# Attention and ternary feed-forward block: front end rebuilt, both batches side by side before the feed-forward, ternary weights on ScalarE, row additions by accumulating transfers

## The edit

Loads: wq, wk and the first half of batch 0's transposed x come as one tensor in two transfers; weights are laid out by partition on the host; small constants are packed into one tensor and come, with the bias row and the bo and b2 rows, over ScalarE's queue. The q/k bias comes as one row, TensorE spreads it over the partitions with a row of ones, and ScalarE copies it out. TensorE does all eight q/k tiles first and then takes the two batches' attention products in turn, all before the first feed-forward matmul. Each batch's last maximum is subtracted by VectorE, the others by GpSimd. The ternary weights are two ScalarE passes (scale and add 12582912, which rounds; subtract it and take the sign) in place of sign on ScalarE and compare-multiply on VectorE. bo and b2 are added to the residual by accumulating DMAs from GpSimd's queue instead of by GpSimd. Epsilon goes into the variance through three constant columns next to the statistics, so the operation that added it is gone. The second feed-forward product uses banks 0, 1, 6, 7 for both batches.

```diff
-        WARM = 7
+        WARM, BIAS = 6, 7
         QK = [(0, 1, 2, 3), (4, 5, 6, 7)]
-        G = (0, 6)
-        KV = (1, 7)
+        G = (0, 4)
+        KV = (1, 5)
         M = [(KV[b], G[b]) for b in range(NB)]
-        QT = [(2, 3), (0, 1)]
-        O = [(4, 5), (6, 7)]
-        GAMMA = (6, 2)
+        QT = [(2, 3), (6, 7)]
+        O = QT
+        GAMMA = (3, 7)
         XT = [(0, 1), (6, 7)]
         F1 = (2, 3, 4, 5)
-        F2 = [(0, 1, 5, 0), (6, 7, 1, 2)]
-        s_w = {n: sem(f"s_{n}") for n in ("wq0", "wq1", "wk", "bqk", "wv", "ident", "mask", "bv", "bo", "wo", "w1_0", "w1_1", "w2_0", "w2_1", "b1", "b2")}
+        F2 = (0, 1, 6, 7)
...
         def high_by_dve(b, f):
-            return f % 2 if b == 1 else 0
+            return f % 2
         def low_by_pool(b, f):
-            return int(f % 2 == 1 and f < NF - 1 or (b, f) == (0, NF - 2))
+            return int(f % 2 == 1 and f < NF - 1)
...
-                load(wqk[:, c, 0:D], wqk_src[:, c, 0:D], s_w[f"wq{c}"])
-                load(xt[0][:, c, 0:S // 2], xt_src[0][:, c, 0:S // 2], s_xt[c])
-            load(wqk[:, :, D:2 * D], wqk_src[:, :, D:2 * D], s_w["wk"])
-            load(xt[0][:, :, S // 2:S], xt_src[0][:, :, S // 2:S], s_xt_rest)
-            load(bqk_rows[:, :], bqk.to_broadcast([P, 2 * D]), s_w["bqk"])
-            load(xt[1][:, :, :], xt_src[1], s_xt_second)
-            for c in range(2):
-                load(w1[:, c, :], w1_src[:, c, :], s_w[f"w1_{c}"])
+                load(lead_sb[:, c, :], lead[:, c, :], s_lead[c])
+            load(xt_rest[:, :, :], x_rest, s_xt_rest)
+            load(xt_second[:, :, :], x_second, s_xt_second)
+            load(w1[:, 0, :], w1_t[:, 0, :], s_w["w1_0"])
             load(xs[0][:, :, :], x[0].rearrange("(p j) c -> p j c", j=NJ), s_x[0])
-            load(wv[:, :, :], wv_t.rearrange("(c p) n -> p c n", p=P), s_w["wv"])
-            load(bv_col[:, :], bv, s_w["bv"])
-            load(mask[:, :], mask_c, s_w["mask"])
-            load(ident[:, :], ident_c, s_w["ident"])
+            load(w1[:, 1, :], w1_t[:, 1, :], s_w["w1_1"])
+            load(wvo[:, :, :, :], wvo_t, s_w["wvo"])
+            for half in range(2):
+                rows = slice(half * NF // 2, (half + 1) * NF // 2)
+                load(w2[:, rows, :], w2_t[:, rows, :], s_w[f"w2_{half}"])
             load(xs[1][:, :, :], x[1].rearrange("(p j) c -> p j c", j=NJ), s_x[1])
...
+            def qk_part(b, j, c):
+                if b == 1 and j == NJ - 1 and c == 0:
+                    pe.wait_ge(bias_ready, 1)
+                part = mm(ps[:, QK[b][j], :], x_cols(b, j, c), lead_sb[:, c, 0:2 * D], c == 0, c == ND - 1)
+                if c == ND - 1:
+                    part.then_inc(qk_done, 1)
...
             def q_transpose(b):
-                pe.wait_ge(s_w["ident"], 16)
-                if b == 0:
-                    pe.wait_ge(qk_added, NJ)
-                else:
-                    pe.wait_ge(x1lo_ready, ND * b)
+                pe.wait_ge(s_w["consts"], 16)
+                pe.wait_ge(w_scaled, b + 1)
...
                         if part is x1_hi:
-                            if n == 0:
-                                pe.wait_ge(thr_done, 4)
-                                pe.wait_ge(r1_done, 2)
+                            if n < 2:
+                                pe.wait_ge(r1_done, n + 1)
                             if b == 0 and f % (NF // 2) == 0:
                                 pe.wait_ge(w_quant, 1 + f // (NF // 2))
                             if n >= NH:
                                 pe.wait_ge(h_ready, n - NH + 1)
-                            if F1[n % NH] in F2[0][:NJ - 1] and NF <= n < NF + NH:
-                                pe.wait_ge(r2_done, NJ - 1)
...
             def ffn2(b, j, chunks=range(NF)):
-                if b == 0 and j == 0 and chunks[0] == 0:
+                if b == 0:
                     pe.wait_ge(w_quant, 4)
-                    pe.wait_ge(qt_ready, NB * ND)
-                if b == 0 and j == NJ - 1:
-                    pe.wait_ge(r2_done, 1)
-                if b == 1 and j == 0:
-                    pe.wait_ge(x1lo_ready, NB * ND)
-                if b == 1 and j >= 2:
-                    pe.wait_ge(r2_done, NJ)
+                    pe.wait_ge(x1lo_ready, j + 1)
+                else:
+                    pe.wait_ge(r2_done, j + 1)
                 for f in chunks:
                     if j == 0:
                         pe.wait_ge(hlo_ready[low_by_pool(b, f)], up_to(low_by_pool, low_by_pool(b, f), b, f, NF))
                     for part in (h_hi, h_lo):
-                        last = mm(ps[:, F2[b][j], 0:D], part[b][:, f, j * P:(j + 1) * P], w2q[:, f, :],
+                        last = mm(ps[:, F2[j], 0:D], part[b][:, f, j * P:(j + 1) * P], w2q[:, f, :],
                                   f == 0 and part is h_hi, f == NF - 1 and part is h_lo)
...
+            pe.wait_ge(s_w["bqk"], 16)
+            mm(ps[:, BIAS, :], ones[0:1, :], bqk_row[:, :], True, True).then_inc(bias_done, 1)
+            for c in range(ND):
+                pe.wait_ge(s_lead[c], 16)
+                for j in range(NJ // 2):
+                    qk_part(0, j, c)
+            pe.wait_ge(s_xt_rest, 16)
+            for j in range(NJ // 2, NJ):
                 for c in range(ND):
-                    if half.start == 0:
-                        pe.wait_ge(s_w[f"wq{c}"], 16)
-                        pe.wait_ge(s_xt[c], 16)
-                    else:
-                        pe.wait_ge(s_w["wk"], 16)
-                    last = qk_part(0, 0, c, half)
-            last.then_inc(qk_done, 1)
-            for j in range(1, NJ):
-                if j == NJ // 2:
-                    pe.wait_ge(s_xt_rest, 16)
-                for c in range(ND):
-                    last = qk_part(0, j, c)
-                last.then_inc(qk_done, 1)
-            def qk_second(j, c, cols=slice(0, 2 * D)):
-                if j == 0 and c == 0:
-                    pe.wait_ge(s_xt_second, 16)
-                part = qk_part(1, j, c, cols)
-                if c == ND - 1 and cols.stop == 2 * D:
-                    part.then_inc(qk_done, 1)
+                    qk_part(0, j, c)
+            pe.wait_ge(s_xt_second, 16)
             for j in range(NJ - 1):
                 for c in range(ND):
-                    qk_second(j, c)
-            g_half(0, 0, range(1))
+                    qk_part(1, j, c)
             k_total(0)
-            g_half(0, 0, range(1, NJ))
+            for c in range(ND):
+                qk_part(1, NJ - 1, c)
+            weight_total(0)
+            g_half(0, 0)
             g_half(0, 1)
-            for c in range(ND):
-                qk_second(NJ - 1, c, slice(0, D))
+            g_half(1, 0)
             kv_product(0)
+            k_total(1)
+            g_half(1, 1)
             q_transpose(0)
-            weight_total(0)
-            qk_second(NJ - 1, 0, slice(D, 2 * D))
             m_product(0)
-            qk_second(NJ - 1, 1, slice(D, 2 * D))
+            weight_total(1)
+            kv_product(1)
             o_product(0)
-            g_half(1, 0)
-            k_total(1)
-            weight_total(1)
-            g_half(1, 1)
+            q_transpose(1)
+            m_product(1)
+            o_product(1)
             x1_transpose(0)
-            kv_product(1)
             ffn1(0, (0, 1))
             for f in range(2, NF):
                 ffn1(0, (f,))
-                if f == 2:
-                    m_product(1)
-                if f == 4:
-                    q_transpose(1)
-                if f == 6:
-                    o_product(1)
             for chunks in (range(NF - 2), range(NF - 2, NF)):
                 ffn2(0, 0, chunks)
                 ffn2(0, 1, chunks)
-            ffn2(0, 2, range(2))
             x1_transpose(1)
-            ffn2(0, 2, range(2, NF))
+            ffn2(0, 2)
...
         @block.scalar
         def _(act):
+            act.dma_start(bqk_row[:, :], bqk).then_inc(s_w["bqk"], 16)
+            act.dma_start(const_cols[:, :], consts).then_inc(s_w["consts"], 16)
+            act.dma_start(bo_b2_rows[:, :, :].rearrange("p a d -> p (a d)"), bo_b2.to_broadcast([P, 2 * D])).then_inc(s_w["bo_b2"], 16)
             def exp_tile(b, j):
-                by = shifted_by_pool(b, j)
-                act.wait_ge(qk_shift[by], up_to(shifted_by_pool, by, b, j, NJ))
+                if j == NJ - 1:
+                    act.wait_ge(qk_shift[1], b + 1)
+                else:
+                    act.wait_ge(qk_shift[0], (NJ - 1) * b + j + 1)
                 nc.scalar.activation(qk_exp[b][:, j, :], qk_pre[:, j, :], ACT.Exp).then_inc(exp_done, 1)
-            def half_of(i, c):
+            def sums(i, c):
                 w, wq = ((w1, w1q), (w2, w2q))[i]
                 half = slice(c * w.shape[1] // 2, (c + 1) * w.shape[1] // 2)
-                return w[:, half, :], wq[:, half, :]
-            def signs(i, c):
-                w, wq = half_of(i, c)
```

(211 more changed lines are left out.)

181 lines of the change are left out of this document (76 added, 105 removed).

## What the kernel has to compute

```python
_kernel_exp = lambda x: jnp.exp(x - jnp.max(x, axis=-1, keepdims=True))     # max over the 16 channels of a head
q, k, v = proj(Wq, bq), proj(Wk, bk), proj(Wv, bv)                          # x @ W.T + b, split in heads
q_kern, k_kern = _kernel_exp(q), _kernel_exp(k)
kv = jnp.einsum('bhsd,bhse->bhde', k_kern, v)
k_sum = jnp.sum(k_kern, axis=2)
denom = jnp.einsum('bhqd,bhd->bhq', q_kern, k_sum) + 1e-06
y = jnp.einsum('bhqd,bhde->bhqe', q_kern, kv) / denom[..., None]
x = _layernorm(x + (y @ Wo.T + bo))

_quantize = lambda W: jnp.clip(jnp.round(W / (jnp.mean(jnp.abs(W)) + 1e-5)), -1.0, 1.0)
h = jax.nn.relu(x @ _quantize(W1).T + b1)
x = _layernorm(x + (h @ _quantize(W2).T + b2))
```

## Where the time went without the edit

| | |
|---|---|
| timed, three runs | 92.39, 95.05, 91.72 us (median 92.39) |
| profiled execution, slowest core's span | 93.8 us (cores 87.4 to 93.8) |
| busy PE, PEld | 81.9 us (87%), 65.7 us (70%) |
| busy DVE, ACT, POOL | 67.8 us (72%), 44.3 us (47%), 42.7 us (46%) |
| chain that ended last | PE 48%, DVE 16%, POOL 12%, issue 9%, DMA 8% |
| feed-forward on PE | 47.56 to about 87 us |
| granted TensorE clock, mean of the core | 0.838 on the profiled core, 0.915 to 0.969 on six others |

### Its profile

How to read it: one execution, slowest core, us unless ns; L and a number is a source line. 1 busy time by engine, 2 the same in 40 slices (tenths; PEclk the granted TensorE clock), 3 DMA queues, 4 the chain that set the end, 5 groups by cost and what they waited for, 6 DMA issues and landing times.

```text
span 93.8 us, 1115 instructions; the slowest of 8 cores (87.4 to 93.8 us)
## 1 busy us (share of the span) xinstructions
PE 81.9 (87%) x372; PEld 65.7 (70%) x372; DVE 67.8 (72%) x128; ACT 44.3 (47%) x76; POOL 42.7 (46%) x48
## 2 busy tenths in 40 slices
PE   5758999928999999999579999999999999999900
PEld 5625444315787778887468898889998889999800
DVE  0000299998999985869999999986568688975560
ACT  5000026992815474253408989436044989422220
POOL 1000004288319008869990551873943955044330
PEclk9999999986588888888888888888888888888888
DMA  1699999999720000000000000000000000006211
GB/s 48 97 246 163 259 335 350 242 234 279 189 52 0 0 7 0 3 0 0 0 0 0 0 0 3 7 0 0 0 3 0 0 0 0 0 7 247 86 59 56
DMA packets 5302, 6.97 MB, mean 74 GB/s; under 512 B 816, under 2 KB 4272, under 8 KB 5296
## 3 DMA queue, kind: packets, MB, share of 16 engines
q1 hardware_dynamic: 5296, 6.90, 27.6%
HBM read 5.85 MB, written 1.05 MB: 73 GB/s over the span
## 4 chain that ended last, share of the span: by engine, by line
PE 48%; DVE 16%; POOL 12%; issue 9%; DMA 8%; SPq 3%; POOLq 1%; DVEq 0%
PE ps L253 46%; DMA bqk_rows<-bqk 8%; POOL k_tok L787 5%; DVE w1q L651 4%; DVE xs L682 3%; DVE qk_max L580 3%; POOL xs L790 3%; SPq L208 3%; DVE qk_pre L575 3%; POOL qk_pre L774 2%; DVE qk_pre L584 1%; POOL rstd L813 1%; PE ps L333 1%; PE ps L302 1%; POOLq L41 1%
## 5 line engine op out<-in xcount | busy, mean ns | idle before, releaser
L253 PE MATMUL ps<-wqk,xt 128*128 128x512 f32 (+1 forms) x40 | 16.0, 541 | 1.9 <-DMA xt<-x_t 1.6
L253 PE MATMUL ps<-w2q,h_hi 128*128 128x256 f32 x64 | 17.3, 306 | 0.0
L253 PE MATMUL ps<-w2q,h_lo 128*128 128x256 f32 x64 | 17.2, 305 | 0.0
L774 POOL TENSOR_TENSOR qk_pre<-qk_pre,qk_max 128x512 f32<-128x512 f32 x5 | 5.3, 1058 | 21.4 <-DVE qk_max L580 21.4
L253 PEld LDWEIGHTS ps<-w2q,h_hi 128*128 128x128 f32 x64 | 14.1, 220 | 0.1
L253 PEld LDWEIGHTS ps<-w2q,h_lo 128*128 128x128 f32 x64 | 14.1, 220 | 0.1
L575 DVE TENSOR_TENSOR qk_pre<-ps,bqk_rows 128x512 f32<-128x512 f32 x8 | 5.5, 684 | 11.6 <-DMA bqk_rows<-bqk 11.2
L821 POOL TENSOR_TENSOR h_lo<-h_full,h_hi 128x512 fp32r<-128x512 f32 x7 | 10.2, 1454 | 8.1 <-ACT h_full L521 6.1
L253 PEld LDWEIGHTS ps<-wqk,xt 128*128 128x128 f32 x40 | 7.7, 202 | 8.7 <-issue 5.8
L253 PE MATMUL ps<-x_hi,w1q 128*128 128x512 f32 x32 | 11.5, 454 | 1.7 <-DVE thr L640 1.7
L520 ACT ACTIVATE h_hi<-ps,b_col 128x512 fp32r<-128x512 f32 x12 | 8.4, 703 | 9.3 <-PE ps L253 9.2
(11 more groups left out here) (65 smaller groups left out, 132.2 us busy)
## 6 DMA issues: line engine op xcount, KB each, us to landing
w<-w_t SPq DMA_DIRECT2D x4, 512.0 KB, 11.9
xs<-x SPq DMA_DIRECT2D x2, 512.0 KB, 12.1
xt<-x_t SPq DMA_DIRECT2D x1, 512.0 KB, 9.1
out<-res SPq DMA_DIRECT2D x1, 512.0 KB, 3.0
out<-res SPq DMA_DIRECT2D x4, 128.0 KB, 1.8
wqk<-wqk_t SPq DMA_DIRECT2D x2, 128.0 KB, 3.5
xt<-x_t SPq DMA_DIRECT2D x2, 128.0 KB, 3.7
wqk<-wqk_t SPq DMA_DIRECT2D x1, 256.0 KB, 4.9
```

Of the source, the lines that this page charges most:

```text
L253: return nc.tensor.matmul(dst, lhs, rhs, start=start, stop=stop)
L774: nc.gpsimd.tensor_tensor(heads(qk_pre[:, j, :]), heads(qk_pre[:, j, :]), qk_max[:, j, :].unsqueeze(2).to_broadcast([P, 2 * HEADS, HD]), A ...
```

## A guess before measuring

TensorE was taken to bound the kernel where the change acts. Terms: -6.5 + 1.9 - 0.2 = -4.8 us, plus some 0.6 us from GpSimd: -5.4 us from 92.39 us, giving 87.0 us, range 84.5 to 90.3 us.

## Measured

Change in run time: +5.3%.

The changed kernel takes 97.27 us (median of 96.79, 96.89, 97.64 and 98.11), the kernel before 92.31 us on the same chip: ratio 1.053, 95% interval 1.046 to 1.061. It is slower. Ratios that come with an interval leave out executions in which one die ran slower than the other, so they can differ a little from the quotient of the medians given beside them.

What follows compares the result with a forecast made beforehand.

Steps and rivals of the forecast that it cites:

- The feed-forward stage is some 7 us shorter: Feed-forward stage: batch 1's m product, q transpose and o product (6.8 us) run before it, leaving it some 7 us shorter.
- Another gap, about 1.2 us, before the third output tile: Batch 0's third output tile waits for batch 1's x1_low behind two residual groups on VectorE, about 1.2 us.
- The front end saves 6.5 us: Before the feed-forward: earlier QK start and two waits gone, together about 6.5 us.
- 2.5 to 3: Start of the QK block: two merged lead transfers with fewer issues and an earlier bias, worth 2.5 to 3 us.
- 1.71 and 1.73 us: Front end: the 1.71 us wait for batch 0's exponentials and the 1.73 us wait for the weight threshold go.
- near 47.5 us: Start of the feed-forward stage: no earlier than before, near 47.5 us, despite the products moved ahead of it.
- in the forecast (0.7 us): Between x1_transpose(0) and ffn1: the 0.59 us copy and the way around it become exposed, costing 0.7 us.
- The two small gains: Tail loses one VectorE operation, 0.2 us; GpSimd no longer adds rows beside VectorE, some 0.6 us.
- The rival named for the other side: Late accumulating transfers and ScalarE's weight passes delay batch 1's k sum and q path 6 us: 93.5 us; over 2% slower 0.05.

## Looking back

### Why the prediction was wrong

It forecast 87.0 us, 5.4 us less; measured were 97.27 us, 5.0 us more. The main cause is that TensorE, once batch 1's last three attention products were gone from the feed-forward stage, waited there for VectorE and GpSimd and then ran for over 3 us at half clock (granted 0.5, that is 1.2 of 2.4 GHz): at full clock that stage took 7.0 us more for batch 0's output tiles, against 6.5 us saved in its first product. Without low clocks on whole cores the changed kernel is 1.6% slower than the kernel before (1.016, interval 1.006 to 1.025, measured where none of the changed kernel's cores fell below a clock of 0.92). The rest, some 3 us, is a granted clock of 0.81 from about 41 us on, on four of the eight cores: within one execution their TensorE ended at 89.8 us in the median and that of the four others at 86.8, and the metric takes the slowest core. Two low-clock cores (0.838) stood in the profile of the kernel before as well, so the split is rough.

**"The feed-forward stage is some 7 us shorter": this step failed.** At full clock batch 0's first feed-forward product did shrink, from 14.26 to 7.74 us. Of the 6.5 us, 5.2 are the three products (the forecast read 6.8 from a core at a clock of 0.81), and 1.3 are luck: on five of the six quicker cores of the kernel before, the first eight feed-forward records ran at half clock (granted 0.53 over 3.47 us on core 1) behind a wait of 3.32 us, which the forecast's core did not have:

```profile
43.07 0.66 PE L333 MATMUL ps<-ident,xs 128*128 128x128 f32 x4 [3.32 <-DVE xs L682]
```

But the first two output tiles then took 8.83 us instead of 4.21, and the stretch behind them 4.63 instead of 2.28: 4.62 + 2.35 = 7.0 us given back. TensorE waited 0.58, 0.57 and 1.56 us for low parts of the hidden values, ran for 3.5 us at the lower clock level (0.52 granted; 3.3 us at 0.50 on the slowest core), and then waited again, 1.59 us for batch 1's x1_low (x_lo, the low part of its normalised input). What held the low parts up was order: VectorE normalised batch 1 (1.69 us at 57.27) before it made the high part from which GpSimd makes a low part.

Runs show it. With batch 1's last normalisation work put behind the hidden parts the kernel took 0.999 of the kernel before (0.994 to 1.004), beside 1.016 for the changed kernel on that chip. With separate PSUM banks for batch 1's transposes as well, so that the third output tile need not wait, it took 90.2 us, 0.963 of the kernel before (0.951 to 0.975); on a chip where low clocks came again it took 92.85 us, 4.1% less than the changed kernel but only 1.3% less than the kernel before. These two leave the front end as it is, and on the chip without low clocks they reach two thirds of the forecast gain. Moving the same three products in the kernel before, without any change of VectorE's order, made it 11.9% slower (10.0 to 13.8%), most of it ahead of the feed-forward, where the products waited for VectorE.

Not tested is a second part of the change in that stage. In the kernel before ScalarE makes all high parts of batch 0; in the changed one VectorE makes half of them, and GpSimd's low parts wait for these:

```profile
L773 POOL TENSOR_TENSOR h_lo<-h_full,h_hi 128x512 fp32r<-128x512 f32 x6 | 8.4, 1397 | 8.7 <-DVE h_hi L653 8.7
```

The wait of 1.42 us for the last of GpSimd's low parts, which stayed in both modified kernels, may come from this; no run puts these casts back on ScalarE.

**"Another gap, about 1.2 us, before the third output tile": right in kind, too small.** The wait was 1.36 to 1.59 us, but the stage grew by 2.3 us. A wait that is followed by a lower clock costs more than its length: where order alone was changed, 1.99 us of waiting for x_lo were followed by 3.6 us at 0.53. The Trainium skill, "TensorE: Matmul & The Clock Gate", Part 1, has TensorE's clock fall from 2.4 to 1.2 GHz when it is idle. The two levels agree with the trace; the rows before that stretch show waits with short work between them (busy 1.25 of 3.40 us), not one long idle time.

**"The front end saves 6.5 us": it saved about 4.** (Its terms as stated, 2.5 to 3, 1.71 and 1.73 us, add up to 5.9 to 6.4.) With 5.2 us of products moved ahead of it, the feed-forward began at 48.03 us in the median of the full-clock cores and at 47.24 in the kernel before; over all eight cores it is 48.58 and 47.23. That it would begin near 47.5 us was nearly right. The missing term is the start: the lead data landed in time and the QK block began at 5.42 us, but its first eight records took 1061 ns in the median against 592 ns for later ones, at a granted clock that reads 1.00. So the first tile reached VectorE at 11.02 us, and of the 2.5 to 3 us about 0.3 came in the median: VectorE began at 10.4 to 11.2 us on the eight cores, and at 9.7 to 13.3 in the kernel before, where on four of them it waited for TensorE and not for the bias. Three more warm-up matmuls did not help (11.21 us); why these records are slow stays open. The waits of 1.71 us for the exponentials and 1.73 us for the threshold went as forecast; in their place came 1.14 us for kv_t, 0.53 for m and 0.64 for x_hi, of which only the last was in the forecast (0.7 us). The two small gains, 0.2 us from the tail and 0.6 from GpSimd, show in no run: from batch 1's second product to TensorE's end it took 10.20 us, before 10.02.

**The clock was no term of the sum.** The kernel before had two cores at 0.838 in its profile, and the forecast's stage times were read from one of them, whose clock was 0.81 or less from about 20 us on. But it did not ask whether TensorE with fewer gaps would meet the lower clock more often. On one chip the kernel before stayed above 0.91 in seven runs, and the changed kernel had four to six cores below 0.90 in five of six, at 96.6 to 98.7 us, and 94.4 us in the one without. On another the changed kernel ran six times with no core below 0.92, while the kernel before had it once in 17. So it varies from chip to chip, or from moment to moment, and on one chip it went with the kernel; what in the kernel brings it about was not isolated. The Trainium skill, "TensorE: Matmul & The Clock Gate", Part 1, tells of a peak-current limit that takes a whole die to 13/16 when three of its cores run dense matmuls. The level agrees with 0.81; the whole die does not always: cores 2, 3, 6 and 7 had it here, two on each die, and the measurement decides.

**The rival named for the other side did not happen.** It had the added rows' transfers and ScalarE's weight passes delay batch 1 by 6 us, to 93.5 us (87.0 + 6 is 93.0). No row has TensorE or VectorE waiting for an accumulating transfer, and ScalarE's eight weight passes fitted between its other work.

### What to carry to other kernels

Before you take work out of a stage of the busiest engine, list what the other engines have to deliver in that stage and when: the work may have been their cover, and then their order has to be changed in the same step. The sum alone does not tell: VectorE was busy 18.12 of 20.90 us of that stage before and 13.75 of 21.16 us after, and TensorE waited only after, because another batch's normalisation stood ahead of what it needed next. Read the stage times from several cores at full clock, and price a wait of TensorE with the slower records that follow it. With eight cores, look at every core's clock in both kernels before a difference is put down to code.

### What the runs showed of the hardware

The same half clock followed the waits around: behind the h_lo waits (0.58, 0.57 and 1.56 us) in the changed kernel, behind the 1.99 us wait for x_lo when only the order was changed, and nowhere in the feed-forward stage when the longest waits were 1.42 us for h_lo and 0.54 for x_lo.

VectorE and GpSimd hold each other up. In the changed kernel, core 2, a 128x256 multiply on VectorE with two inputs in SBUF, and GpSimd's multiply beside it:

```profile
31.79 2.59 DVE L603 TENSOR_TENSOR kv_t<-kv_raw,const_cols 128x256 f32<-128x256 f32 x1
...
31.70 2.40 POOL L758 TENSOR_TENSOR qk_sum<-qk_exp,k_sum 128x1024 f32<-128x1024 f32 x1 [1.75 <-ACT k_sum L450]
```

VectorE's took 2.59 us and ended just after GpSimd's, where batch 1's took 0.43 us; TensorE waited 1.14 us for it. In a later execution it ended before GpSimd's began, and took 0.42 us; GpSimd's took 2.40 and 2.42 us, so here only VectorE lost. GpSimd can lose too: its low part at 59.98 us, beside VectorE's work on hidden parts, took 1.98 us, where the one before took 1.27. The Trainium skill, "GPSIMD Engine Reference", section 8, says that GpSimd shares its SBUF interfaces with VectorE and that the two contend when VectorE's instruction has two SBUF inputs; the 2.59 us agree.
